# In the packed attention stage, adds and low parts move from GpSimd to VectorE, and the context copy moves to ScalarE

**Profiler page.** One profiled execution on the slowest core, in us unless ns is written; L12 is line 12 of the kernel. 1 busy time (PEld: TensorE's weight loads), 2 busy tenths in 40 slices (PEclk: granted clock), 3 DMA queues, 4 the chain that ended last, 5 costly groups with the idle time before them and its releaser, 6 DMA issues. The chain is left out here.

```text
span 3750.2 us, 45179 instructions
## 1 busy us (share of the span) xinstructions
PE 3044.9 (81%) x14970; PEld 1726.7 (46%) x14971; DVE 2435.1 (65%) x3762; ACT 1294.4 (35%) x1543; POOL 1085.3 (29%) x626
## 2 busy tenths in 40 slices
PE   7804888756999995898799799896989988989886
PEld 4503777645889993122232232222444444444443
DVE  5567667555666663876667667763776677676673
ACT  2100111122444441255455455562333333333331
POOL 1200566502544543011011011001333333343342
PEclk9955899857999997699999999997999999999998
DMA  3100333352232224312330430301001011011011
GB/s 116 67 30 6 91 82 81 49 182 62 47 78 58 56 33 80 62 32 29 66 53 11 70 56 8 56 8 44 15 32 41 9 43 43 7 55 54 6 44 57
DMA packets 121862, 189.35 MB, mean 50 GB/s; under 512 B 35453, under 2 KB 85650, under 8 KB 115280
## 3 DMA queue, kind: packets, MB, share of 16 engines
q1 hardware_dynamic: 94960, 152.80, 15.9%
q0 software_dynamic: 26752, 34.64, 5.7%
HBM read 124.65 MB, written 61.08 MB: 50 GB/s over the span
## 5 line engine op out<-in xcount | busy, mean ns | idle before, releaser
L2015 DVE TENSOR_REDUCE main_neg_max_half<-main_test 128x1 f32<-128x512 f32 x1024 | 652.4, 686 | 235.0 <-PE main_test L1838 221.3
L1945 ACT ACTIVATE main_probs<-main_score 128x1024 f32<-128x1024 f32 x512 | 501.1, 1022 | 437.6 <-PE main_score L1853 437.1
L1838 PE MATMUL main_test<-main_k_stack,main_q_stack 96*128 96x512 bf16 x1024 | 387.0, 410 | 115.5 <-DVE main_neg_max_half L2015 74.2
L2541 ACT ACTIVATE packed_probs<-packed_score 128x1024 f32<-128x1024 f32 x256 | 262.3, 1024 | 557.1 <-PE packed_score L2424 554.6
L2664 DVE TENSOR_REDUCE packed_neg_max_half<-packed_test 128x1 f32<-128x512 f32 x512 | 333.2, 686 | 94.0 <-PE packed_test L2405 86.1
L1853 PE MATMUL main_score<-main_q_stack,main_k_stack 98*128 98x512 bf16 x1024 | 312.9, 389 | 19.8 <-ACT main_mod L1929 6.0
L1838 PEld LDWEIGHTS main_test<-main_k_stack,main_q_stack 96*128 96x128 bf16 x1024 | 86.1, 98 | 522.1 <-DVE main_neg_max_half L2015 467.0
L2405 PE MATMUL packed_test<-packed_k_a,packed_q_a 128*128 128x512 f32 x512 | 217.0, 467 | 110.1 <-DVE packed_neg_max_half L2664 88.8
L1865 PE MATMUL main_acc<-main_probs,main_v 128*32 128x512 f32 x2048 | 278.4, 614 | 6.4 <-DVE main_context L2007 4.3
L2436 PE MATMUL packed_acc<-packed_probs,packed_v 128*64 128x512 f32 x1024 | 280.7, 659 | 0.0
L2611 POOL TENSOR_TENSOR packed_sum_late<-packed_sum_late,packed_probs 128x1024 f32<-128x1024 f32 x64 | 150.9, 2358 | 391.3 <-ACT packed_probs L2541 391.1
(11 more groups left out here) (398 smaller groups left out, 6582.9 us busy)
## 6 DMA issues: line engine op xcount, KB each, us to landing
keep_ffn_w_raw<-in_l_w SPq DMA_DIRECT2D x16, 1024.0 KB, 6.0
keep_ffn_w_raw<-in_l_w SPq DMA_DIRECT2D x24, 512.0 KB, 4.4
main_q_stack<-scratch_q_parts SPq DMA_DIRECT2D x48, 256.0 KB, 9.8
main_k_stack<-scratch_k_parts SPq DMA_DIRECT2D x48, 256.0 KB, 19.3
packed_rden<-scratch_rden SPq DMA_DIRECT2D x32, 256.0 KB, 3.4
scratch_q_parts<-main_parts SPq DMA_DIRECT2D x8, 768.0 KB, 4.0
scratch_k_parts<-main_parts SPq DMA_DIRECT2D x8, 768.0 KB, 6.0
scratch_xn<-linattn_xn SPq DMA_DIRECT2D x4, 1024.0 KB, 6.6
```

Of the source, the lines that this page charges most:

```text
L1838: pe.matmul(take_test()[:, :], q_stack[0:STACK, h, t * P:(t + 1) * P], k_stack[0:STACK, h, chunk_at(chunk)], start=True, stop=True).then_i ...
L1945: act.activation(probs[t % 2][j][:, :], take_unit()[:, :], ACT.Exp).then_inc(unit_used, 1)
L2015: dve.tensor_reduce(neg_max_half[:, x // QC, x % QC:x % QC + 1], take_test()[:, :], AX.X, ALU.max, negate=True).then_inc(test_used, 1)
L2541: act.activation(probs[h % 2][t % RING][:, :], take_unit()[:, :], ACT.Exp).then_inc(unit_used, 1)
```

**Timings so far.**

| what | value |
| --- | --- |
| median of the runs | 3755.13 us |
| the profiled execution, its time / its span | 3752.37 us / 3750.2 us |
| last stage | about 2640 us to the end; 32 heads |
| busy in 2900 to 3000 us: TensorE, VectorE, ScalarE, GpSimd | 90.77, 69.09, 33.19, 35.93 us |
| granted TensorE clock, 2700 to 3500 us | 0.93 to 0.97 of full speed |
| TensorE waiting for VectorE's row maxima (L2664) before L2405, 2700 to 3500 us | 64.7 us, 34 times, longest 6.5 us |
| TensorE waiting for the copy of the denominators (L2683), same stretch | 9.8 us, 23 times |
| GpSimd, one late add (L2611), 128x1024 | median 2354 ns |
| GpSimd, one low part (L2596, L2598), 64x1024 | mean 2358, 2372 ns |
| VectorE, one high part (L2660, L2661), 64x1024 | mean 1075, 680 ns |
| VectorE, sum of the two denominators (L2696), 128x8 | mean 1567 ns |
| VectorE, context copy (L2678) and normalising (L2703), 64x1024 | mean 1222, 1215 ns |
| ScalarE, a copy of 64x1024 (L2572) | mean 1055 ns |

**Task.**

```python
q = (xq @ Win[:, :h] + bi[:h]).reshape(b, sq, nh, hd).transpose(0, 2, 1, 3)
k = (xkv @ Win[:, h:2 * h] + bi[h:2 * h]).reshape(b, sk, nh, hd).transpose(0, 2, 1, 3)
v = (xkv @ Win[:, 2 * h:] + bi[2 * h:]).reshape(b, sk, nh, hd).transpose(0, 2, 1, 3)
scores = jnp.einsum('bhqd,bhkd->bhqk', q, k) / jnp.sqrt(jnp.asarray(hd, q.dtype))
probs = jax.nn.softmax(scores, axis=-1)
ctx = jnp.einsum('bhqk,bhkd->bhqd', probs, v)
...
ctx = ctx * (1.0 - CAUSAL_W) + causal_ctx * CAUSAL_W
meta_ctx = _mha(ctx, ctx, mc_Win, mc_bin, mc_Wout, mc_bout, META_HEADS)
```

**Change tried.**

`add_late` and `low_parts` (formerly `split_head`) run on VectorE: the low parts of head h + 2 behind the maxima of step 0, a late add behind the early add of each of steps 1 to 3. `take_context` runs on ScalarE, ahead of the exponentials of step 1; normalising now waits for it. GpSimd keeps the placing of the values and the addition of the bias rows.

```diff
@@ ScalarE @@
                     for s, (h, t, fresh, old, units, _) in enumerate(plan.steps(now)):
+                        if t == Packed.CONTEXT_AT and not (now.first and h < 2):
+                            take_context(h, n * MH + h - 2)
                         wait(act, pv_done, n * STEPS + s - 1)
...
+                def take_context(h, number):
+                    if not isinstance(number, int) or number > 1:
+                        act.wait_ge(head_ready, number - 1)
+                    act.wait_ge(pv_done, number * BLOCK + ST)
+                    act.activation(context[own(h), :], acc[own(h), :], ACT.Copy).then_inc(context_ready, 1)
@@ GpSimd @@
-                def split_head(h, number):
-
-                    pool.wait_ge(high_done, number + 1)
-                    pool.wait_ge(copied, number + 1)
-                    pool.nop(nofuse=True)
-                    pool.drain()
-                    pool.tensor_tensor(q_a[other(h), h, :], raw["q"][h // 2][own(h), :], q_a[own(h), h, :].bitcast(F32), ALU.subtract)
-                    pool.drain()
-                    pool.tensor_tensor(k_b[own(h), h, :], raw["k"][h // 2][own(h), :], k_a[own(h), h, :].bitcast(F32), ALU.subtract)
-                    pool.drain().then_inc(split_done, 1)
...
-                def add_late(h, t, used, number):
...
-                        if t == 0 and ahead:
-                            split_head((h + 2) % MH, n * MH + h + 2)
-                        if t > 0 and old:
-                            if t == 1:
-                                wait(pool, den_ready, n * MH + h - 1)
-                            add_late((h - 1) % MH, t + BLOCK, plan.exps(now, s)[1], n * MH + h - 1)
@@ VectorE @@
+                def low_parts(h, number):
+
+                    dve.wait_ge(high_done, number + 1)
+                    dve.tensor_tensor(q_a[other(h), h, :], raw["q"][h // 2][own(h), :], q_a[own(h), h, :].bitcast(F32), ALU.subtract)
+                    dve.tensor_tensor(k_b[own(h), h, :], raw["k"][h // 2][own(h), :], k_a[own(h), h, :].bitcast(F32), ALU.subtract).then_inc(split_done, 1)
...
-                def take_context(h, number):
-                    dve.wait_ge(pv_done, number * BLOCK + ST)
-                    dve.tensor_copy(context[own(h), :], acc[own(h), :]).then_inc(context_ready, 1)
...
+                def add_late(h, t, used, number):
+
+                    if t > BLOCK + 1:
+                        dve.wait_ge(late_added, ADDS * number + t - BLOCK - 1)
+                    dve.wait_ge(unit_used, used)
+                    left = probs[h % 2][(t - 1) % RING] if t == BLOCK + 1 else sum_late
+                    dve.tensor_tensor(sum_late[:, :], left[:, :], probs[h % 2][t % RING][:, :], ALU.add).then_inc(late_added, 1)
...
                     dve.wait_ge(rden_in, number * 16 + 16)
+                    dve.wait_ge(context_ready, number + 1)
...
-                        if t == Packed.CONTEXT_AT and has_den:
-                            take_context(h, number - 2)
                         if t == 0 and fresh and not (last and h >= 2):
                             high_parts((h + 2) % MH, plan.units_before(n) if h == 0 else plan.exps(now, s - 1)[1])
                         for x in tests:
                             do_test(n, now.before, *x)
+                        if t == 0 and fresh and not (last and h >= 2):
+                            low_parts((h + 2) % MH, number + 2)
                         if t == Packed.INVERT_AT and has_den:
                             invert(number - 2)
                         if fresh and t > 0:
                             add_early(h, t, plan.exps(now, s)[0], number)
+                        if old and t > 0:
+                            add_late((h - 1) % MH, t + BLOCK, plan.exps(now, s)[1], number - 1)
```

More of the change, by code:

```diff
@@ L2585, in _ @@
                 take_both(act, turn)
+                take_context(MH - 1, ALL_HEADS - 1)
             @block.gpsimd
             def _(pool):
-                def split_head(h, number):
-                    pool.wait_ge(high_done, number + 1)
-                    pool.wait_ge(copied, number + 1)
-                    pool.nop(nofuse=True)
-                    pool.drain()
-                    pool.tensor_tensor(q_a[other(h), h, :], raw["q"][h // 2][own(h), :], q_a[own(h), h, :].bitcast(F32), ALU.subtract)
-                    pool.drain()
-                    pool.tensor_tensor(k_b[own(h), h, :], raw["k"][h // 2][own(h), :], k_a[own(h), h, :].bitcast(F32), ALU.subtract)
-                    pool.drain().then_inc(split_done, 1)
                 def place_values(h):
                     pool.tensor_copy(v[:, :, h, :], v_raw[:, :, h * MHD:(h + 1) * MHD]).then_inc(v_ready, 1)
-                def add_late(h, t, used, number):
[L2606 to L2611, removed]
                 def bias_rows(sequence):
@@ L2639, in _ @@
                 pool.wait_ge(weights_in, 16 * N_WEIGHTS)
-                split_head(0, 0)
                 pool.wait_ge(unit_used, 4)
@@ L2643, in _ @@
                 place_values(1)
-                split_head(1, 1)
                 take_both(pool, turn)
@@ L2765, in _ @@
                 high_parts(0, 2)
+                low_parts(0, 0)
                 high_parts(1, 2)
+                low_parts(1, 1)
                 for x in plans[0].first_tests:
@@ L2773, in _ @@
                 normalise(MH - 2, END - 1, 1)
-                take_context(MH - 1, END)
                 do_test(2 * BATCH, (1, BATCH - 1), "den", -1, 0)
```

**Effect.** The edit saved 1.3% of the run time.

The changed kernel takes 3704.4 us (median of 4 runs, 3698.58 to 3712.45) against 3753.11 us of the kernel before on the same chip: ratio 0.9874, 95% interval 0.9848 to 0.9901. That is faster, by 49 us or 1.3% at the medians. Five more runs of the changed kernel on another occasion gave 3694.21 us and a ratio of 0.9851 (0.9827 to 0.9875). The profiled execution after has a span of 3696.9 us.

A forecast was written before the change was run, and what follows sets the result against it. TensorE was taken to bound the last stage, waiting nearly always for VectorE's row maxima at the head turn. Gains of 22 us (turns), 12 us (heads without projections) and 8 us (clock) gave 3713 us, range 3680 to 3745.

The forecast's parts named there:

- VectorE's busy time stays level: VectorE, last stage: five new instructions, 6.0 us a head, against the 1.2 us copy, 4.0 and some 0.4 us less stretching.
- The prices: VectorE's three adds and two subtractions a head, priced at 1.2 us each, 6.0 us, from the shortest add.
- TensorE waits less for VectorE: Turn from step 3 to step 0: 0.7 us less a head, 22 us over 32 heads; 12 us more without projections.
- the 12 us for the heads without projections: Steps 1 and 2 of eight heads, no projection hiding VectorE's savings: perhaps 1.5 us more each.
- Clock regained: Eight matmuls behind the turn's wait: a sixth of the 1.6 us of each head comes back, 8 us.
- Low parts fall into VectorE's idle time ahead of the context copy: Low parts, moved to VectorE, fall where it idled 2.78 us ahead of the context copy.
- ScalarE takes the copy for nothing: ScalarE, a third busy, takes the 1.2 us context copy from VectorE at no cost.
- The way to the other side: Added VectorE instructions over 1.2 us, or step 1 denominators delayed: TensorE waits 1 us more a head, 3790 us; slower 0.07.

**Why the prediction was right in its direction and size, and where it missed.**

**The main cause.** The kernel became 49 us faster (3753.11 to 3704.4 us) because VectorE was no longer held by GpSimd's instructions, its adds above all. With every instruction in its place and only GpSimd's adds and subtractions cut to 8 of 1024 columns, the kernel took 3673.2 us, 76 us less than before. With GpSimd's old load put back into the changed kernel, on data that nobody reads, it took 3821.4 us, where the kernel before took 3749.0 us on the same chip. Moving the late adds alone gave 38 of the 49 us.

**VectorE's busy time stays level: right.** The prediction set 6.0 us a head of new work against the context copy and against the stretching of VectorE's own adds. Over 31 heads of the stage VectorE was busy for 737.6 us before and 739.5 us after, with 119 instructions more. The prices held: an added add took 1.22 us, the low parts 1.22 and 1.28 us. In the same heads the early adds fell from 1.78 and 2.98 us to 1.22 and 1.23 us, the sum of the denominators from 1.57 to 0.16 us, the first high part (the rounded copy of the queries) from 1.00 to 0.69 us. That last mean had come nearly whole from two high parts of 4.99 us, held by GpSimd's addition of the bias rows; the prediction knew the mean and not its cause.

**TensorE waits less for VectorE: right as a cause, too large in size, and at the turns right by luck.** The forecast was 0.7 us at each turn from step 3 of a head to step 0 of the next, 22 us in all, and 12 us more in the eight heads without projections, 34 us. TensorE's idle time in the 31 heads fell by 24.3 us, from 112.6 to 88.3. Head by head, all its waits for the row maxima in this stretch divide like this:

| waits for row maxima | before, us | after, us |
| --- | --- | --- |
| 2 turns, high part held by the bias rows before | 13.1 | 2.5 |
| 6 turns with output rows ahead of the sum of the denominators | 7.5 | 12.7 |
| the other 23 turns | 44.6 | 28.9 |
| all 31 turns | 65.2 | 44.1 |
| later in the heads without projections | 13.1 | 7.2 |
| later in the other heads | 13.1 | 11.6 |

The turns gave 21.1 us where 22 were forecast, but not 0.7 us each. Half of it, 10.5 us, came from two turns at which a high part is no longer held for 5 us, which stood nowhere in the forecast; no run took the bias rows away alone, so this split is read from the profiles. At six turns the wait grew by 0.9 us (1.27 to 2.14 us in one of them): the sum of the denominators had taken only 0.4 us there, as VectorE came to it when GpSimd's add was nearly over, and the added late add costs 1.2 us. Most of the other turns gave more than forecast, as one that was looked at closely, with its wait of 2.20 us and then 1.29; three at which TensorE had hardly waited lost 1.2 to 2.5 us each. The mis-sized term is the 12 us for the heads without projections: the wait fell by 5.9 us there, and 3.6 us came back in them, mostly as a wait for the joined maxima, which now stand behind two adds in step 2 (4.6 us in all 31 heads, 1.1 before).

**Clock regained: mis-sized the other way.** A sixth of the 1.6 us that a head lost behind its wait was expected back, 8 us. TensorE's busy time fell by 20.8 us for the same matmuls, 19.7 us of it in the products of probabilities and values, which include the eight matmuls behind the turn; the granted clock of the stretch rose from 0.96 to 0.98. Of the groups of eight that the timelines show whole, 19 of 118 took over 2.5 us before and 3 of 118 after, the others 1.94 us. At that turn they went from 3.52 us at a clock of 0.53 to 1.94 us at 1.00. A wait does not always cost the clock: behind the waits of 2.0 to 2.2 us at those six turns after the change the eight still took 1.94 us. The Trainium skill, "TensorE: Matmul & The Clock Gate", section "Part 1: The HAM clock gate", has the same two levels, 1.2 and 2.4 GHz, and the lower one as that of an idle engine. The miss in the waits (10 us too much) and the miss in the clock (13 us too little) nearly cancelled. The forecast of 3713 us lay as close as it did by that luck.

**Low parts fall into VectorE's idle time ahead of the context copy: right only together with the third part of the change.** With the copy left on VectorE and the rest of the change made, TensorE's wait for the denominators of step 1 was 22.0 us in the 31 heads instead of 12.2 us.

**ScalarE takes the copy for nothing: right for ScalarE, too little for VectorE.** No term of the sum stood for it. ScalarE's exponentials keep their 1.02 us and no wait of TensorE names its context copy. But taking the copy from VectorE shortened the 31 heads by 5.9 and 8.9 us in two pairs of profiles (medians 3694.2 and 3708.4 us in the second pair). It pays for what the low parts cost without it: moved on top of the late adds, with the copy still on VectorE, they made the 31 heads 4.6 us longer. On top of the moved late adds (987.3 us for the 31 heads), the other two parts together brought 1.3 us by one profile of the whole change (986.0) and 7.4 us by the other (979.9), and how much they bring in the whole time stays open within the spread of the runs.

**The way to the other side**, that the five added instructions would cost more than 1.2 us each or hold up the denominators, did not come about: they took 1.22 to 1.28 us, and the wait for the denominators is 12.2 us before and after.

**What to carry to other kernels.**

Before GpSimd is given work in order to relieve VectorE, look in the trace at VectorE's instructions that read SBUF: if the same instruction has two lengths (here 1.2 and 3.2 us for an add with two inputs, 0.7 and 5.0 us for a rounding copy with one) and the long ones end with or just after one of GpSimd's, GpSimd's help can cost more than it brings. Here three adds of 2.35 us a head on GpSimd cost VectorE more time than doing them itself: its busy time fell by 25 us in 31 heads when it took them over. Look at each turn and not at the mean, too: two long holds were half of what the turns gave. What GpSimd keeps did no harm beside VectorE's work on PSUM (its addition of the bias rows, 4.55 us, beside row maxima), and an instruction that holds up nobody by its size (8 columns) can hold up the bounding engine by its place.

**What the runs showed that was not expected.**

- Shrinking GpSimd's adds and subtractions to 8 columns, without giving the work to VectorE, freed 118 us of VectorE's busy time in 31 heads, 3.8 us a head. So VectorE's busy share of 72% in these heads before (737.6 of 1031.1 us) was in part waiting, shown as work.
- The hold goes both ways. GpSimd's copy of 128x512 takes 0.70 us on average in the 31 heads before and 0.66 us with the late adds alone moved, but 1.08 us in the changed kernel, where 13 of 29 take 1.56 to 1.68 us. One of these starts behind one of VectorE's low parts: in the timeline after, at 3028.38 us it takes 1.57 us, just behind a low part that runs from 3028.25 to 3029.47 us.

```profile
3028.38 1.57 POOL L2600 COPY packed_v<-packed_v_raw 128x512 f32<-128x512 f32 x1 [24.85 <-PE packed_acc L2436]
```

- It costs nothing here: no wait of TensorE in the profile names the placing of the values.
